# Sending the down products of two expert iterations together

## The chip, the cores and the metric

The kernel runs on one core of a Trainium2 chip, in one launch. The metric is device microseconds for the whole program, as a median over runs.

## What is computed

Two blocks in a row act on an image batch `x` of 4 x 32 x 32 x 64. Each adds a mixing part and a feed-forward part to its input:

```
x = x + L0_conv(ln(x))       # spherical-harmonic convolution
t = t + L0_ffn(ln(t))        # 16 experts, top 2 of 16 gates
x = x + L1_conv(ln(x))       # 3x3 convolution with sign-scaled weights
t = t + L1_ffn(ln(t))        # router per image, 8 experts, layer norm

def _L0_ffn_ref(x, gate_w, gate_b, w1, w2, w3):
    logits = jnp.einsum('bsd,de->bse', x, gate_w) + gate_b
    top_probs, top_idx = jax.lax.top_k(softmax(logits), 2)
    dispatch = ...                      # two gates per token, the other 14 are zero
    hidden = silu(x @ w1[e]) * (x @ w2[e])          # for each expert e
    out = sum over e of (hidden @ w3[e]) * dispatch[e]
```

The change lies in `L0_ffn`. All 16 experts are computed for all tokens, and the gate is multiplied into the hidden values.

## The kernel before

The program is written engine by engine: each engine has its own stream of instructions in a fixed order, and semaphores join the streams. An instruction that waits holds up everything behind it on its engine.

The expert loop has 64 iterations: 4 groups of 1024 tokens (`cp`), and in each the 16 experts (`e`); `it = 16*cp + e`. An iteration has two halves of 512 tokens, units `u = 2*it` and `u = 2*it + 1`. One unit passes through the engines thus:

- PE, `hidden(it, half)`: two f16 matmuls for h1 (L639, L640), two for h2 (L643, L644). h1 has two PSUM banks, so L639 waits for the SiLU of unit u-2; h2 has three, so L643 waits for the t of unit u-3.
- ACT: SiLU of h1 (L960).
- DVE: t = h2 times SiLU (L1350). It waits until the gate product of unit u-4 has been made, since t has four buffers.
- POOL: the gate product (L1084), t times the row of gates that a DMA has spread over the partitions. Twelve of the 128 products are made by DVE (L1362, and two at L1356).
- PE, `down(it)`: both halves times w3[e] in f32 (L653), each half on 64 columns of the array, four matmul instructions in all. All 16 experts of a group add up in one PSUM bank, `yp`. `down(it)` waits for both gate products of its iteration.

Gate products have eight buffers: POOL's product of iteration `it` waits until `down(it-4)` is done (`y_done`).

On PE, iteration `it` sends `hidden(it, 0)`, `hidden(it, 1)`, and then `down(it - LAG)` with `LAG = 3`. Between the two halves stand other things at certain experts: in the later groups a convolution of the group before (`conv`, 27 or 36 matmuls at L605, at e = 1 and 15), transposes (`back` L592 at e = 5, `turn` L563 at e = 6 or 7 and at 13), gate logits (`gates` L570 at e = 8) and the turned gates (`turn_gates` L577 at e = 12). DVE's stream has layer norms, convolution sums and gate choices after its two t of an iteration: at e = 5 `add_experts` and `ln_a`, at e = 8 to 10 `gate_logits`, `gate_choice`, `gate_dense`, at e = 11 `split_low` (L1174), which `turn` at e = 13 waits for. ACT has squares, splits and PSUM copies after its two SiLU.

After the loop come the last downs, `conv(5)`, and the second block's feed-forward part.

Of the kernel before, what the change touches and what calls it, by code (L numbers as in the profile page):

```python
# [22 lines left out]
E0, HID = 16, 128  # L23
E1 = 8
PAIR = 8
NP_ = NT // PAIR
# [9 lines left out]
LAG = 3  # L36
# [47 lines left out]
def build(nc, t, out):  # L84
    ctx = ExitStack()
    with ctx:
# [288 lines left out]
        def gated(eng, u):  # L375

            eng.wait_ge(hid_ok, u - dve_units(u))
            if dve_units(u):
                eng.wait_ge(hid_dve, dve_units(u))
# [72 lines left out]
        def _(pe):  # L452
# [105 lines left out]
            def turn(u):  # L558

                pe.wait_ge(split_lo, split_use[u] + 1)  # L560
                m0_take(u)
                for j in range(PAIR):
                    last = nc.tensor.transpose(M0[:, j * P:(j + 1) * P], xs[:, j].rearrange("p a c -> p (a c)"), eye16[:, :])  # L563
                last.then_inc(m0_ready, 1)

            def gates(cp):
                pe.wait_ge(m0_free, m0_use[f"P{cp}"] + 1)
                m1_take(f"G{cp}")
                for j in range(PAIR):
                    last = mm(M1[:, j * 2 * E0:(j + 1) * 2 * E0], XT[cp % 2][:, j * P:(j + 1) * P],  # L570
                              gws[:, :, :].rearrange("p a e -> p (a e)"), start=True, stop=True)
                last.then_inc(m1_ready, 1)

            def turn_gates(cp):
                pe.wait_ge(gate_ok, cp + 1)
                m1_take(f"T{cp}")
                nc.tensor.transpose(M1[:, 0:P], gd[:, :, :].rearrange("p e t -> p (e t)"), eye[:, :]).then_inc(m1_ready, 1)  # L577

            def spread_gates(u):

                pe.wait_ge(m1_free, m1_use["T0"] + 1)
                for j in range(4):
                    row = 4 * u + j
                    last = mm(gb0[u][:, j * P:(j + 1) * P], eye[:, row:row + 1].to_broadcast([P, P]), gT[:, :], start=True, stop=True)
                last.then_inc(spread_ps, 1)

            def back(cp):

                pe.wait_ge(ysb_ok, cp + 1)
                m1_take(f"Y{cp}")  # L590
                for j in range(4):
                    last = nc.tensor.transpose(M1[:, j * P:(j + 1) * P], ysb[:, j * P:(j + 1) * P], eye[:, :])  # L592
                last.then_inc(m1_ready, 1)

            def conv(g):
                t0, n = cgroups[g]
                pe.wait_ge(m0_free, m0_use[f"X{min(t0 + n, NT - 1) // PAIR}"] + 1)
                if g == 0:
                    pe.wait_ge(edge_ok, 8)
                    pe.wait_ge(w_lo, S_CV + 1)  # L600
                m1_take(f"C{g}")
                for i in range(n):
                    for tap in range(TAPS):
                        dh, dw = divmod(tap, 3)
                        last = mm(M1[:, i * P:(i + 1) * P], XC[dw][:, t0 + i + dh, :],  # L605
                                  cvs[:, tap].rearrange("p a c -> p (a c)"), start=(tap == 0), stop=(tap == TAPS - 1))
                last.then_inc(m1_ready, 1)
# [24 lines left out]
            def hidden(it, half):  # L632
                cp, e = divmod(it, E0)
                u = 2 * it + half
                x = XT[cp % 2][:, half * CH:(half + 1) * CH]
                ws = slice(e * HID, (e + 1) * HID)
                if u >= 2:
                    pe.wait_ge(silu_ok, u - 1)
                mm(h1p[u % 2], w1s[:, 0, ws], x, start=True, stop=False)  # L639
                mm(h1p[u % 2], w1s[:, 1, ws], x, start=False, stop=True).then_inc(h1_ready, 1)  # L640
                if u >= 3:
                    pe.wait_ge(t_ok, u - 2)
                mm(h2p[u % 3], w2s[:, 0, ws], x, start=True, stop=False)  # L643
                mm(h2p[u % 3], w2s[:, 1, ws], x, start=False, stop=True).then_inc(h2_ready, 1)  # L644

            def down(it):

                cp, e = divmod(it, E0)
                gated(pe, 2 * it + 2)
                if e == 0 and cp:  # L650
                    pe.wait_ge(ysb_ok, cp)
                for half in range(2):
                    last = mm(yp[C * half:C * half + C, :], w3[:, e, :], hid[(2 * it + half) % HSL],  # L653
                              start=(e == 0), stop=(e == E0 - 1))
                last.then_inc(y_done, 1)
# [32 lines left out]
            for it in range(NP_ * E0):  # L688
                cp, e = divmod(it, E0)
                more = cp + 1 < NP_  # L690
                hidden(it, 0)
                if it == 1:
                    turn_gates(0)
                if cp >= 2 and e == 1:
                    conv(2 * cp - 3)
                if cp and e == 5:
                    back(cp - 1)
                if more and e == 6:
                    turn(f"P{cp + 1}")
                if not more and e == 7:  # L700
                    turn("L0")
                if more and e == 8:
                    gates(cp + 1)
                if more and e == 12:
                    turn_gates(cp + 1)
                if cp and e == 13:
                    turn(f"X{cp - 1}")
                if cp and e == 15:
                    conv(2 * cp - 2)
                hidden(it, 1)  # L710
                if it == 1:
                    spread_gates(0)
                    spread_gates(1)
                if it >= LAG:
                    down(it - LAG)
            down(NP_ * E0 - 3)
            conv(5)
            down(NP_ * E0 - 2)
            down(NP_ * E0 - 1)
# [62 lines left out]
        def _(act):  # L782
# [38 lines left out]
            def high_half(i):  # L821

                raw, out16 = wsplit[i]
                act.wait_ge(scale_ok, next(n + 1 for n, (_, end) in enumerate(batches) if i < end))
                acti(out16[0], raw, ACT.Copy, scale=sc[:, i:i + 1]).then_inc(w_hi, 1)
# [674 lines left out]
```

## Time and profile before

| | us |
|---|---|
| median of three runs | 373.79 (371.81, 373.79, 374.10) |
| the profiled execution | 372.42 |
| its span, first to last instruction | 370.3 |
| of which the expert loop, about | 88.5 to 302.6 |

Times in the profile are counted from the first instruction of the span. The profiled execution takes 2.1 us more than its span. A row of the timeline gives the start, the length, the engine and the line, what it writes and reads, how many instructions are merged into it, and in brackets how long the engine had been idle before it and which work ended that. A matmul's length holds its passage through the array, so matmuls that follow each other overlap in their lengths; their cost is the distance of their starts.

### The profile page before, as it was taken

What the parts mean: (1) busy time and instruction counts of PE and PEld (TensorE: products, weight loads), DVE (VectorE), ACT (ScalarE), POOL (GpSimd) and SP (SyncE); (2) the same over time, 40 slices, a digit from 0 to 9 for tenths busy, and PEclk for the clock granted to TensorE, in tenths of its full rate; (3) what the DMA queues carried; (4) which work ended last, traced back from release to release, by engine and by line L of the source; (5) the groups of instructions that cost most, each with busy time, mean ns of one, the idle gap of its engine ahead of it and who ended that gap; (6) DMA issues with size and microseconds to landing.
All of it is one profiled execution on the core that took longest, in us unless ns stands there. A gap on an engine that the chain in (4) does not pass through costs nothing.

```text
span 370.3 us, 8072 instructions
## 1 busy us (share of the span) xinstructions
PE 292.8 (79%) x3136; PEld 150.8 (41%) x3136; DVE 269.7 (73%) x515; ACT 193.4 (52%) x285; POOL 220.3 (59%) x193
## 2 busy tenths in 40 slices
PE   2573465965989989999899999999999987358940
PEld 2563465852423223333244332353333456354540
DVE  5872452768997978899848889747898456866496
ACT  2686451674547435455554455634555635346841
POOL 6860255020299578969677867874969940073063
PEclk9786596996999999999999999999999999857985
DMA  7875744000596176352294441393341000000002
GB/s 221 341 301 235 243 150 178 3 3 0 188 401 215 56 264 251 131 185 88 63 345 164 144 145 58 104 358 122 125 153 58 1 2 2 0 0 3 4 30 85
DMA packets 14845, 50.16 MB, mean 135 GB/s; under 512 B 2644, under 2 KB 3544, under 8 KB 13400
## 3 DMA queue, kind: packets, MB, share of 16 engines
q1 hardware_dynamic: 14808, 49.66, 37.5%
q8 instruction: 24, 0.39, 0.4%
q14 instruction: 13, 0.11, 0.1%
HBM read 48.34 MB, written 1.31 MB: 134 GB/s over the span
## 4 chain that ended last, share of the span: by engine, by line
PE 40%; DVE 16%; ACT 4%; issue 3%; DVEq 0%; ACTq 0%
PE PC L653 12%; PE PA L639 6%; PE PA L640 5%; PE PA L643 3%; PE PC L605 3%; PE PA L644 3%; DVE Wm L1350 2%; DVE stats L1155 2%; PE PC L643 2%; PE PC L644 1%; DVE stats L1162 1%; ACT Wm L960 1%; ACT regU L1020 1%; DVE stats L1156 1%; PE PC L563 1%
## 5 line engine op out<-in xcount | busy, mean ns | idle before, releaser
L1084 POOL TENSOR_TENSOR regL<-Wm 128x512 f32<-128x512 f32 x114 | 149.2, 1338 | 54.2 <-DMA Wm<-gate_rows 23.6
L960 ACT ACTIVATE Wm<-PA,inv 128x512 f32<-128x512 f32 x128 | 86.9, 687 | 84.9 <-PE PA L640 84.6
L1350 DVE SCALAR_TENSOR_TENSOR Wm<-PA,inv,Wm 128x512 f32<-128x512 f32 x86 | 62.9, 744 | 26.0 <-ACT Wm L960 22.9
L653 PE MATMUL PC<-regL,w 128*64 128x512 f32 x256 | 68.6, 617 | 2.8 <-ACT regL L914 2.8
L639 PE MATMUL PA<-regL,w1s 128*128 128x512 f16 x128 | 49.7, 388 | 0.4 <-ACT Wm L960 0.4
L640 PE MATMUL PA<-regL,w1s 128*128 128x512 f16 x128 | 49.1, 383 | 0.0
L1350 DVE SCALAR_TENSOR_TENSOR Wm<-PC,inv,Wm 128x512 f32<-128x512 f32 x42 | 31.2, 744 | 11.4 <-ACT Wm L960 10.5
L643 PE MATMUL PA<-regL,w2s 128*128 128x512 f16 x86 | 33.2, 386 | 3.4 <-DVE Wm L1350 3.4
L639 PEld LDWEIGHTS PA<-regL,w1s 128*128 128x128 f16 x128 | 12.7, 99 | 55.2 <-ACT Wm L960 44.3
L644 PE MATMUL PA<-regL,w2s 128*128 128x512 f16 x86 | 33.1, 385 | 0.0
L653 PEld LDWEIGHTS PC<-regL,w 128*64 128x64 f32 x256 | 12.9, 135 | 30.0 <-issue 22.1
L478 PE MATMUL PA<-eye_sb 128*128 128x128 f32 x88 | 14.9, 332 | 7.2 <-DMA tab<-in_table 7.2
L788 ACT ACTIVATE Wm<-Wm 128x512 f32<-128x512 f32 x12 | 7.5, 629 | 21.0 <-DVE Wm L1157 21.0
L563 PE MATMUL PC<-eye,xs 128*128 128x128 f16 x96 | 8.6, 242 | 11.7 <-POOL xs L1096 6.6
L478 PEld LDWEIGHTS PA<-eye_sb 128*128 128x128 f32 x88 | 13.7, 242 | 7.4 <-DMA tab<-in_table 7.2
L643 PE MATMUL PC<-regL,w2s 128*128 128x512 f16 x42 | 16.0, 380 | 0.8 <-DVE Wm L1350 0.8
L644 PE MATMUL PC<-regL,w2s 128*128 128x512 f16 x42 | 15.9, 379 | 0.0
L1184 DVE COPY regL<-PA 32x512 f32<-32x512 f32 x8 | 8.1, 1019 | 10.2 <-PE PA L494 10.2
L1043 POOL TENSOR_TENSOR stats<-stats,mhalf 128x8 f32<-128x8 f32 x9 | 14.8, 1644 | 0.7
L643 PEld LDWEIGHTS PA<-regL,w2s 128*128 128x128 f16 x86 | 8.5, 99 | 16.2 <-DVE Wm L1350 6.6
L640 PEld LDWEIGHTS PA<-regL,w1s 128*128 128x128 f16 x128 | 12.6, 99 | 5.3 <-issue 0.3
L1042 POOL TENSOR_SCALAR stats<-stats 128x8 f32<-128x8 f32 x9 | 2.5, 281 | 20.4 <-DVE stats L1162 20.1
(222 smaller groups left out, 541.3 us busy)
## 6 DMA issues: line engine op xcount, KB each, us to landing
Wm<-gate_rows SPq DMA_DIRECT2D x63, 512.0 KB, 4.6
Wm<-in_modes SPq DMA_DIRECT2D x8, 1024.0 KB, 8.0
Wm<-in_w SPq DMA_DIRECT2D x2, 1024.0 KB, 6.5
res<-in_x SPq DMA_DIRECT2D x4, 256.0 KB, 4.1
Wm<-in_pct_inv SPq DMA_DIRECT2D x1, 1024.0 KB, 7.1
out<-res SPq DMA_DIRECT2D x4, 256.0 KB, 2.5
Wm<-in_pct_fwd SPq DMA_DIRECT2D x1, 512.0 KB, 5.0
w<-in_w SPq DMA_DIRECT2D x1, 512.0 KB
```

The source lines that it names most:

```text
L478: mm(PA[:, 3 * CH:3 * CH + P], eye[:, :], eye[:, :], start=True, stop=True)
L563: last = nc.tensor.transpose(M0[:, j * P:(j + 1) * P], xs[:, j].rearrange("p a c -> p (a c)"), eye16[:, :])
L605: last = mm(M1[:, i * P:(i + 1) * P], XC[dw][:, t0 + i + dh, :], cvs[:, tap].rearrange("p a c -> p (a c)"), start=(tap == 0), stop=(tap == ...
L639: mm(h1p[u % 2], w1s[:, 0, ws], x, start=True, stop=False)
L640: mm(h1p[u % 2], w1s[:, 1, ws], x, start=False, stop=True).then_inc(h1_ready, 1)
L643: mm(h2p[u % 3], w2s[:, 0, ws], x, start=True, stop=False)
L644: mm(h2p[u % 3], w2s[:, 1, ws], x, start=False, stop=True).then_inc(h2_ready, 1)
L653: last = mm(yp[C * half:C * half + C, :], w3[:, e, :], hid[(2 * it + half) % HSL], start=(e == 0), stop=(e == E0 - 1))
L960: acti(ssb[u % 4], h1p[u % 2], ACT.Silu, scale=inv[:, S_W1:S_W1 + 1]).then_inc(silu_ok, 1)
L1043: nc.gpsimd.tensor_tensor(rstd[i], var[i], mhalf[:, :], ALU.pow).then_inc(ln_rs, 1)
L1084: nc.gpsimd.tensor_tensor(hid[u % HSL], tsb[u % 4], gbc[it % RING][:, half * CH:(half + 1) * CH], ALU.mult).then_inc(hid_ok, 1)
L1350: v.scalar_tensor_tensor(out=tsb[u % 4], in0=h2p[u % 3], scalar=inv[:, S_W2:S_W2 + 1], in1=ssb[u % 4], op0=ALU.mult, op1=ALU.mult).then_in ...
```

## The change

In an even iteration no down is sent. In each odd iteration from 3 on, `down(it-3)` is sent and right behind it `down(it-2)`. So the down of an even iteration stays where it was, three iterations later, and that of an odd iteration comes one iteration earlier, two iterations later. `down(61)`, which stood behind the loop, is now in iteration 63. The number of instructions is the same, and no other engine's stream is touched.

```diff
                 if it == 1:
                     spread_gates(0)
                     spread_gates(1)
-                if it >= LAG:
+                if it >= LAG and it % 2 == 1:
                     down(it - LAG)
-            down(NP_ * E0 - 3)
+                    down(it - LAG + 1)
             conv(5)
             down(NP_ * E0 - 2)
             down(NP_ * E0 - 1)
```

## Rows read from the trace of the kernel before

**Rows 1.** The page: matmul busy time, and the granted clock in 40 slices.

```profile
PE 292.8 (79%) x3136; PEld 150.8 (41%) x3136; DVE 269.7 (73%) x515; ACT 193.4 (52%) x285; POOL 220.3 (59%) x193
...
PEclk9786596996999999999999999999999999857985
```

**Rows 2.** The page's costliest groups: busy us, mean ns, idle before and releaser.

```profile
L1084 POOL TENSOR_TENSOR regL<-Wm 128x512 f32<-128x512 f32 x114 | 149.2, 1338 | 54.2 <-DMA Wm<-gate_rows 23.6
...
L1350 DVE SCALAR_TENSOR_TENSOR Wm<-PA,inv,Wm 128x512 f32<-128x512 f32 x86 | 62.9, 744 | 26.0 <-ACT Wm L960 22.9
```

**Rows 3.** Stretches: length, busy us of PE, PEld, DVE, ACT, POOL; clock, DMA.

```profile
119.60:135.10 15.50, 13.45 (x57) 3.93 (x56) 15.28 (x38) 6.41 (x11) 9.85 (x9) 1.00 0.34 118
135.10:158.20 23.10, 22.18 (x97) 7.47 (x97) 17.39 (x22) 12.56 (x19) 21.59 (x18) 1.00 0.61 226
158.20:183.10 24.90, 23.83 (x123) 8.11 (x119) 24.32 (x60) 12.88 (x22) 19.08 (x16) 1.00 0.28 94
...
219.60:236.40 16.80, 15.72 (x75) 5.02 (x75) 16.20 (x49) 8.04 (x14) 13.02 (x11) 1.00 0.14 42
236.40:265.90 29.50, 28.42 (x178) 11.83 (x178) 18.55 (x27) 15.39 (x23) 21.48 (x19) 1.00 0.56 201
265.90:276.40 10.50, 9.62 (x48) 3.14 (x47) 10.36 (x15) 5.45 (x8) 7.64 (x7) 1.00 0.53 186
```

**Rows 4.** Timeline of PE, iteration 18 and the start of 19.

```profile
146.06 0.39 PE L639 MATMUL PA<-regL,w1s 128*128 128x512 f16 x1
...
147.58 0.38 PE L644 MATMUL PA<-regL,w2s 128*128 128x512 f16 x1
147.89 1.08 PE L653 MATMUL PC<-regL,w 128*64 128x512 f32 x4
148.90 0.39 PE L639 MATMUL PA<-regL,w1s 128*128 128x512 f16 x1
```

**Rows 5.** Timeline of PE: two downs in a row, behind the loop.

```profile
297.40 1.94 PE L653 MATMUL PC<-regL,w 128*64 128x512 f32 x8
```

**Rows 6.** Timeline of PE's weight loads: those of the second of these downs.

```profile
298.31 0.14 PEld L653 LDWEIGHTS PC<-regL,w 128*64 128x64 f32 x2 [0.28 <-issue]
```

**Rows 7.** Timeline of ACT: the SiLU of iteration 18's first half.

```profile
146.71 0.69 ACT L960 ACTIVATE Wm<-PA,inv 128x512 f32<-128x512 f32 x1
```

**Rows 8.** Timeline of PE, in iterations 5, 13 and 56, where DVE releases it.

```profile
107.21 0.39 PE L643 MATMUL PC<-regL,w2s 128*128 128x512 f16 x1 [0.62 <-DVE Wm L1350]
...
107.74 1.08 PE L653 MATMUL PC<-regL,w 128*64 128x512 f32 x4
...
133.15 0.39 PE L643 MATMUL PA<-regL,w2s 128*128 128x512 f16 x1 [1.84 <-DVE Wm L1350]
...
274.51 0.39 PE L643 MATMUL PC<-regL,w2s 128*128 128x512 f16 x1 [0.20 <-DVE Wm L1350]
```

**Rows 9.** Timeline of PE, iteration 29 with its transposes, and 30's start.

```profile
181.67 0.61 PE L563 MATMUL PC<-eye,xs 128*128 128x128 f16 x8
182.12 0.38 PE L639 MATMUL PA<-regL,w1s 128*128 128x512 f16 x1
...
184.09 0.39 PE L639 MATMUL PA<-regL,w1s 128*128 128x512 f16 x1
```

**Rows 10.** Timeline of DVE, in iterations 27, 40 and 53.

```profile
179.75 1.38 DVE L1174 TENSOR_TENSOR xs<-xh,xs 128x512 f16<-128x512 f32 x1
...
219.59 0.75 DVE L1350 SCALAR_TENSOR_TENSOR Wm<-PC,inv,Wm 128x512 f32<-128x512 f32 x1 [0.59 <-ACT Wm L960]
...
265.24 0.75 DVE L1350 SCALAR_TENSOR_TENSOR Wm<-PC,inv,Wm 128x512 f32<-128x512 f32 x1 [0.55 <-ACT Wm L960]
```

**Rows 11.** Timeline of POOL: second product of iterations 3 and 55, four of 15 and 16.

```profile
107.58 1.27 POOL L1084 TENSOR_TENSOR regL<-Wm 128x512 f32<-128x512 f32 x1
...
276.99 1.73 POOL L1084 TENSOR_TENSOR regL<-Wm 128x512 f32<-128x512 f32 x1
...
140.61 4.95 POOL L1084 TENSOR_TENSOR regL<-Wm 128x512 f32<-128x512 f32 x4
```

## The prediction

> **What bounds the kernel now.** I read the page first: PE is the busiest engine, DVE next, and the granted clock is full through the whole expert loop [rows 1], so the clock is no term of the sum. Then I cut the loop into stretches [rows 3]. They are of two kinds, and the argument rests on that. In four of the six shown, DVE is busy 96 to 99% (15.28 of 15.50, 24.32 of 24.90, 16.20 of 16.80, 10.36 of 10.50): it has layer norms and gate choices between its products, and what PE saves there only lengthens PE's wait. In the other two (17.39 of 23.10, 18.55 of 29.50) DVE is busy 63 to 75% and PE sets the pace. Last I read the timelines at the borders, because a change that moves work on PE acts where one engine hands the lead to the other.
>
> **What a down costs alone, and what as the second of two.** In an iteration that PE bounds, the starts go 146.06, 147.58 (the eighth matmul) and 148.90 (the next iteration) [rows 4]. Seven steps take 1.52, so a step is 0.217, and 148.90 - 147.58 - 0.217 = 1.105 us is what a down adds. Of a second down there is a direct row: behind the loop two follow each other, and the eight instructions take 1.94 where four take 1.08 [rows 5, 4]. The second costs 0.86. A pair therefore saves 1.105 - 0.86 = 0.245 us, and two iterations take 2 x 2.84 - 0.245 = 5.43 instead of 5.68. There are 31 pairs in the loop, of which the last (downs 60 and 61) stood back to back before: 30 new ones, 7.35 us if all of it lay on the path.
>
> The second down's weight loads start inside the first's matmuls, at 298.31 with the stream running from 297.40 to 299.34 [rows 6, 5]. The Trainium skill, in "TensorE: Matmul & The Clock Gate", Part 3 (what overlaps and what doesn't), says that a weight load overlaps matmuls in flight only when the row groups differ; here both downs use all 128 rows. By that rule the two pairs of loads, 0.14 each, would stand free and the second down would cost 0.86 + 0.28 = 1.14, so that a pair saved nothing. The row decides for 0.86; the rule is a rival below.
>
> **What may be late inside the pair of iterations.** Without a down between them, an odd iteration follows the even one 1.105 earlier. Now its h1 starts 1.50 after the SiLU it needs has ended (148.90 against 146.71 + 0.69) [rows 4, 7]: 0.39 is left, enough. ACT's other work comes behind the two SiLU of an iteration, and what it delays is needed only after the pair. POOL makes four products in 4.95 [rows 11], under 5.43.
>
> **The sum goes by stretches.** The clock below is the shift of the new kernel against the old one, positive when late, taken at the moment that hands the lead over. Two effects beside the 0.245 count. Where DVE releases PE in an odd iteration, both downs are still to be sent, and before one had been sent while PE would wait anyway: the second, 0.86, is new on the path. Where DVE takes over in an odd iteration, PE gets there without the down that the even iteration used to send: 1.105 early.
>
> 1. Start. PE is released in iteration 5, at 107.21, and sends its down at 107.74 [rows 8]. Now it sends a pair there: +0.86. The second needs the product of iteration 3, which ends at 107.58 + 1.27 = 108.85 [rows 11], 0.25 after the second could start at 108.60; with 0.02 for the release that is +0.27. One pair later (iteration 7) -0.245. Sum +0.88 when DVE takes over in iteration 8 with the gate logits. The waits for products in iteration 3 are covered, since iteration 4 and 5 wait for DVE.
> 2. Release at 133.15 in iteration 13 [rows 8]: +0.86. Pairs in 15, 17, 19, 21, 23: -1.23. DVE is already full from 158.2 [rows 3], but the first half of iteration 24 is an even one, and the next gate logits stand behind it. Net -0.37.
> 3. Release in iterations 28 and 29. PE now reaches the transposes of 29 without a down before them, and waits for L1174, which ends at 179.75 + 1.38 = 181.13 [rows 10]. Load 0.05 later and first transpose 0.21 after that: 181.39 instead of 181.67 [rows 9]. From there 0.45 to L639, three steps to L644, 2.18 for the pair (1.32 + 0.86): 184.67 against 184.09, +0.58. Pairs in 31 to 39: -1.23. DVE is idle until ACT's SiLU just before the gate logits of 40 (219.59) [rows 10], so PE's shift passes on. Net -0.65.
> 4. The same release in 45: +0.58. Pairs in 47, 49, 51: -0.74. DVE takes over in iteration 53, odd, idle until then for the SiLU (265.24) [rows 10]: -1.105. Net -1.26.
> 5. Release in 56, an even iteration, at 274.51 [rows 8]: nothing new. The pair in 57 could send its second down at 277.68, but the product of iteration 55 ends at 276.99 + 1.73 = 278.72 [rows 11]: +1.10. Pairs in 57, 59, 61: -0.74. Iteration 62 sends no down, and 63 has the same two as before: -1.105. Net -0.74.
>
> Together +0.88 - 0.37 - 0.65 - 1.26 - 0.74 = -2.14 us. The profiled execution took 372.42, so it becomes 370.28. The three runs lie at 371.81, 373.79 and 374.10; with the profiled one their mean is 373.03, and their median is 1.37 above the profiled. I give 373.03 - 2.14 = 370.9. What follows the loop starts on the last t and the last downs and moves with them.
>
> **Bounds.** The saving of a pair lies between nothing and 0.245. The waits for late products (0.27 and 1.10) lie between nothing, if POOL gets ahead, and about 1.1 in each stretch. The release terms (0.86, 0.86, 0.58, 0.58) lie between nothing, if PE catches up while DVE is still behind, and these values. All gains without the costs reach 7.35 and a little more by the early take-overs.
>
> **Rivals.**
>
> *The whole saving arrives.* DVE's stretches are not hard limits: DVE's work starts earlier by what PE saved, and releases wait less. For it: even there PE's busy share is 87 to 96% [rows 3]. Against it: DVE at 98%. 30 x 0.245 = 7.35, giving 365.7. Chance 0.26, from there up to 369.3.
>
> *POOL becomes the bound (slower).* Its product takes 1.338 on the mean [rows 2], with starts 1.24 apart at best; but some take 1.73 [rows 11]. DVE and POOL now work in bursts together. If half the products take the long form, four need 4 x (1.24 + 1.73)/2 = 5.94; before, two iterations took 5.68. 0.26 more in each of some 16 pairs that PE bounds now is +4.2, giving 377.2. It decides from a mean step of 5.43/4 = 1.36 on, and is slower than before from 1.42 on. Against it: 1.24 is the step where PE bounds. Chance 0.13.
>
> *The pair saves nothing.* Inside the loop the second down's loads stand free, two times 0.14 [rows 6], and it costs 1.14: the sum is (1.14 + 0.27) + 1.14 + 0.86 + (0.86 - 1.105) + (1.10 - 1.105) = +3.2, giving 376.2, within 1%. Against it the row of 1.94 [rows 5]. Chance 0.05. The rule that the Trainium skill states, above, would lead to this one.
>
> *The forecast*: 0.56, own range 368.5 to 373.
>
> **How the numbers follow.** About 1%, 3.7 us, is what a measurement of this kernel can tell from no change. Faster: nearly all of the first rival and 0.04 of the forecast, 0.28. Slower: the POOL rival and 0.01 of the forecast, 0.14. Within 1%: 0.58. The range leaves out the outer half of the first rival and the outer half of the POOL one: 366.5 to 375.5.
>
> **What would show it.** In the changed profile: rows of L653 with eight instructions and 1.94 (right) or 2.2 (the pair saves nothing). In stretches between 135 and 158, two iterations 5.43 apart. Iteration 14 should start 0.88 + 0.86 = 1.74 later than before, iteration 32 some 0.8 later, and the loop should end some 2.1 earlier. PE's waits for L1084 in front of second downs should appear in iterations 3, 5 and 57 and hardly elsewhere; if they stand in most pairs, POOL is the bound. It is wrong if DVE's stretches shorten, or if POOL's products lengthen.

## The result: 0.9% slower, and the profile after

The changed kernel takes 377.45 us as a median of nine runs (374.64 to 380.76), the kernel before 373.35 (371.65 to 375.04). The ratio is 1.0089, 95% interval 1.0058 to 1.0120. One of the nine runs (380.76) was in a slower state; such runs are left out of the ratios and of the mean spans, here and below. The profiled execution takes 377.45 with a span of 374.2, against 372.42 and 370.3.

The page of the kernel after: busy times, granted clock in 40 slices, and one of the costliest groups (they answer to [rows 1, 2]).

```profile
PE 289.5 (77%) x3136; PEld 155.9 (42%) x3136; DVE 274.2 (73%) x515; ACT 192.4 (51%) x285; POOL 220.4 (59%) x193
...
PEclk9785598986999989999999999999999999857995
...
L1084 POOL TENSOR_TENSOR regL<-Wm 128x512 f32<-128x512 f32 x114 | 149.2, 1338 | 59.2 <-DMA Wm<-gate_rows 24.9
```

PE is busy 3.3 us less than in [rows 1], so some of its saving is there. POOL's product has the same mean, 1338 ns [rows 2]. But DVE, whose stream was not touched, is busy 4.5 us longer. And the clock has a new notch in the slice at 131 to 140 us.

PE's waits of the kernel after, by line and releaser (total, times, longest):

```profile
PE PA L643 <- DVE Wm L1350: 5.4, 5, 3.0
...
PE PC L605 <- DVE res L1304: 2.8, 3, 1.3
...
PE PC L653 <- POOL regL L1084: 1.5, 4, 0.6
...
PE PC L605 <- ACT regG L922: 1.1, 3, 0.4
```

The same view of the kernel before:

```profile
PE PA L643 <- DVE Wm L1350: 3.4, 4, 1.8
...
PE PC L605 <- DVE res L1304: 0.6, 3, 0.3
```

The waits for POOL's products are small, as forecast. The largest new waits are those of the convolutions (L605): 0.6 became 2.8 + 1.1 = 3.9. The wait at L643 grew from 3.4 to 5.4.

Where did the time go? The table takes the start of PE's first L639 in an iteration (at 56 the start of DVE's t, 270.50 before and 274.59 after; at the loop's end that of the transposes at L592, 304.34 and 308.23), after minus before, less the 0.16 by which the profiled loop already started later. It cuts where the sum of the prediction, its ledger by stretches, cuts.

| stretch | forecast | measured |
|---|---|---|
| to iteration 12 | +0.88 | +0.71 |
| 12 to 24 | -0.37 | +1.96 |
| 24 to 40 | -0.65 | +0.73 |
| 40 to 56 | -1.26 | +0.53 |
| 56 to the loop's end | -0.74 | -0.20 |
| sum | -2.14 | +3.73 |

Each of the last four stretches is off by 0.5 to 2.3. The rows show three causes.

**The convolutions wait.** Timeline of PE after, in iterations 31 and 33:

```profile
189.49 0.38 PE L644 MATMUL PC<-regL,w2s 128*128 128x512 f16 x1
190.25 1.12 PE L605 MATMUL PC<-cvs,regG 128*128 128x128 f16 x17 [0.38 <-ACT regG L922]
...
197.48 0.38 PE L644 MATMUL PA<-regL,w2s 128*128 128x512 f16 x1
199.13 1.67 PE L605 MATMUL PC<-cvs,regG 128*128 128x128 f16 x27 [1.27 <-DVE res L1304]
```

Timeline of ACT after, the last shifted copy, and of DVE after, the sums of the previous convolution:

```profile
189.20 0.99 ACT L922 ACTIVATE regG<-PC 128x992 f16<-128x992 f16 x1
```

```profile
197.32 0.75 DVE L1350 SCALAR_TENSOR_TENSOR Wm<-PC,inv,Wm 128x512 f32<-128x512 f32 x1
197.99 0.48 DVE L1303 SCALAR_TENSOR_TENSOR res<-PC,inv,res 128x256 f32<-128x256 f32 x1
198.50 0.48 DVE L1304 SCALAR_TENSOR_TENSOR res<-PC,inv,res 128x256 f32<-128x256 f32 x1
```

Timeline of PE before, iteration 33:

```profile
195.28 0.38 PE L644 MATMUL PA<-regL,w2s 128*128 128x512 f16 x1
195.82 1.67 PE L605 MATMUL PC<-cvs,regG 128*128 128x128 f16 x27 [0.16 <-DVE res L1304]
```

The convolution of iteration 33 needs a PSUM bank, which DVE frees at the end of L1304, behind the last t of iteration 32. A step of PE is 0.217, so the convolution could start at 197.48 + 0.217 = 197.70 and starts at 199.13: 1.44 of wait, where it was 195.82 - 195.50 = 0.32. The down of iteration 32 used to fill this time; now it comes behind. In iteration 31 the convolution waits 190.25 - 189.71 = 0.54 for a copy on ACT, before 0.0. The pattern stands at 33 and 49 (1.12 more each) and at 31, 47 and 63 (0.54 each): 3.86 in all.

**The clock fell in iteration 13.** Timeline of PE after:

```profile
130.69 0.38 PE L640 MATMUL PA<-regL,w1s 128*128 128x512 f16 x1
134.04 0.61 PE L643 MATMUL PA<-regL,w2s 128*128 128x512 f16 x1 [2.96 <-DVE Wm L1350]
134.44 0.63 PE L644 MATMUL PA<-regL,w2s 128*128 128x512 f16 x1
135.00 3.02 PE L653 MATMUL PC<-regL,w 128*64 128x512 f32 x8
137.96 0.39 PE L639 MATMUL PA<-regL,w1s 128*128 128x512 f16 x1
```

Stretches after (columns as in [rows 3]):

```profile
134.00:137.50 3.50, 3.46 (x10) 0.90 (x10) 1.96 (x3) 0.00 (x0) 3.39 (x3) 0.54 0.98 357
137.50:161.00 23.50, 22.57 (x104) 8.42 (x100) 18.25 (x24) 12.42 (x19) 20.16 (x17) 1.00 0.55 193
```

The idle time before L643 grew from 1.84 [rows 8] to 2.96, since no down stands in front of it now. Behind it the granted clock is 0.54 on the mean of 3.5 us, so nearly all of that stretch ran at the lower level of 1.2 GHz, and the pair takes 3.02 instead of 1.94. Iteration 14 starts 2.40 later against 12, not 0.86: 1.5 for the clock.

**DVE's work grew where it takes the lead.** Timeline of DVE after, in iterations 22 and 23, and POOL's products around it (seven merged):

```profile
161.99 0.97 DVE L1156 TENSOR_SCALAR stats<-stats 128x8 f32<-128x8 f32 x1
162.99 1.71 DVE L1157 TENSOR_TENSOR Wm<-res,stats 128x512 f32<-128x512 f32 x1
```

```profile
154.59 9.56 POOL L1084 TENSOR_TENSOR regL<-Wm 128x512 f32<-128x512 f32 x7
```

The same two timelines of the kernel before:

```profile
160.34 1.03 DVE L1156 TENSOR_SCALAR stats<-stats 128x8 f32<-128x8 f32 x1
161.41 0.69 DVE L1157 TENSOR_TENSOR Wm<-res,stats 128x512 f32<-128x512 f32 x1
```

```profile
151.80 9.54 POOL L1084 TENSOR_TENSOR regL<-Wm 128x512 f32<-128x512 f32 x7
```

Before, POOL's row of products ended at 161.34 and L1157 started at 161.41: 0.69. After, L1157 starts at 162.99 while the products run to 164.15, and ends at 164.70, 0.55 after them: 1.71. In the view of groups by form, the rows of L1156, L1157, L1169, L1174 and L1362 sum to 67.2 us before and 72.3 after. The Trainium skill, "SBUF — State Buffer", in the section on who interferes with whom, says that a DVE operation with two inputs in SBUF and a GpSimd operation that reads SBUF use one pair of ports as an exclusive lock, so that one waits until the other is through. The rows of L1157, which has two such inputs, agree with it. L1156 reads one tensor and is long in both kernels (0.97 and 1.03). The last group of runs tests what POOL has to do with either.

### The profile page after: what moved, and what is told of

It reads as the page before. It is cut to its first block, busy times and chain, and to the rows that moved or that the text cites. A ratio compares the mean times of both kernels' runs of the same rounds, so it can differ in the third digit from the quotient of the medians.

```text
span 374.2 us, 8072 instructions
## 1 busy us (share of the span) xinstructions
PE 289.5 (77%) x3136; PEld 155.9 (42%) x3136; DVE 274.2 (73%) x515; ACT 192.4 (51%) x285; POOL 220.4 (59%) x193
## 4 chain that ended last, share of the span: by engine, by line
PE 34%; DVE 19%; ACT 6%; issue 5%; DVEq 0%; POOL 0%; ACTq 0%; POOLq 0%
PE PC L653 11%; PE PA L639 5%; PE PA L640 4%; DVE Wm L1350 3%; PE PC L605 3%; PE PA L643 2%; PE PA L644 2%; ACT Wm L960 2%; DVE stats L1155 1%; DVE xs L1174 1%; PE PC L643 1%; ACT regG L922 1%; PE PC L644 1%; DVE stats L1162 1%; ACT regU L1020 1%
## 5 line engine op out<-in xcount | busy, mean ns | idle before, releaser
L1084 POOL TENSOR_TENSOR regL<-Wm 128x512 f32<-128x512 f32 x114 | 149.2, 1338 | 59.2 <-DMA Wm<-gate_rows 24.9
L653 PE MATMUL PC<-regL,w 128*64 128x512 f32 x256 | 64.2, 616 | 4.4 <-ACT regL L914 2.8
L639 PE MATMUL PA<-regL,w1s 128*128 128x512 f16 x128 | 49.4, 386 | 0.4 <-ACT Wm L960 0.4
L643 PE MATMUL PA<-regL,w2s 128*128 128x512 f16 x86 | 33.4, 388 | 5.4 <-DVE Wm L1350 5.4
L653 PEld LDWEIGHTS PC<-regL,w 128*64 128x64 f32 x256 | 15.6, 138 | 38.5 <-issue 21.6
L639 PEld LDWEIGHTS PA<-regL,w1s 128*128 128x128 f16 x128 | 12.7, 100 | 34.6 <-issue 22.3
L643 PE MATMUL PC<-regL,w2s 128*128 128x512 f16 x42 | 15.9, 380 | 1.4 <-DVE Wm L1350 1.3
L1362 DVE TENSOR_TENSOR regL<-Wm 128x512 f32<-128x512 f32 x12 | 16.0, 1332 | 0.8 <-DMA Wm<-gate_rows 0.4
L643 PEld LDWEIGHTS PA<-regL,w2s 128*128 128x128 f16 x86 | 8.5, 99 | 18.6 <-DVE Wm L1350 9.2
L605 PE MATMUL PC<-cvs,regG 128*128 128x128 f16 x207 | 12.6, 219 | 3.9 <-DVE res L1304 2.8
```

The source lines that it names most:

```text
L1084: nc.gpsimd.tensor_tensor(hid[u % HSL], tsb[u % 4], gbc[it % RING][:, half * CH:(half + 1) * CH], ALU.mult).then_inc(hid_ok, 1)
L1362: v.tensor_tensor(hid[u % HSL], tsb[u % 4], gbc[it % RING][:, half * CH:(half + 1) * CH], ALU.mult).then_inc(hid_dve, 1)
```

## The experiments

**Convolutions out of the way.** In iterations 31, 33, 47 and 49 the convolution is sent behind the pair instead of between the two halves, in the changed kernel and, as a control, in the kernel before.

```diff
-                if cp >= 2 and e == 1:
-                    conv(2 * cp - 3)
...
-                if cp and e == 15:
+                if not more and e == 15:
                     conv(2 * cp - 2)
...
                     down(it - LAG + 1)
+                if cp >= 2 and e == 1:
+                    conv(2 * cp - 3)
+                if cp and more and e == 15:
+                    conv(2 * cp - 2)
```

> The changed kernel, with the convolutions of iterations 31, 33, 47 and 49 moved from between the two halves to behind the pair of downs. Theory 1 (the convolutions wait because the odd iteration comes 1.1 us earlier): their waits of 0.54, 1.44, 0.54 and 1.44 us, of which 0.32 twice was there before, go: some 3.3 us less than the changed kernel, ratio to before about 1.000. Theory 2 (those waits only take the place of other waits, the loss comes from the release in iteration 13 and the clock): the waits go but the loop ends as late, ratio about 1.009.

> The kernel before, with the same four convolutions moved behind the down of their iteration. A control: before, the convolutions of 33 and 49 waited 0.32 each, those of 31 and 47 not at all. Theory 1 (they are late only in the changed kernel): 0 to 0.7 us less, ratio 0.998 to 1.000. If the place behind the down is better in itself: 0.995 or less.

The changed kernel goes to 0.999 [0.995, 1.003], its mean span from 374.05 to 370.95. The control stays at 1.0007 [0.9975, 1.0038], with a mean span of 370.86 against 371.51 of the kernel before beside it: by itself the move is worth some 0.65 at most, which is what the two old waits of 0.32 come to. Timeline of PE in iteration 33 of the moved version:

```profile
197.39 1.94 PE L653 MATMUL PC<-regL,w 128*64 128x512 f32 x8
199.26 1.68 PE L605 MATMUL PC<-cvs,regG 128*128 128x128 f16 x27
```

The pair covers the wait. So the convolutions' waits are the largest part of the loss, some 2.5 to 3 us of it: 3.1 between the mean spans, of which the control gains up to 0.65 as well.

**The clock kept up.** Matmuls on the identity, into a PSUM bank that is free then, fill PE's wait in iteration 13: 24, then 13, in the changed kernel, 8 in the kernel before; and in one more run 8 behind the loop, in a wait for DVE of 1.74. The computation needs none of them.

```diff
+                if u == 27:
+                    for _ in range(13):
+                        mm(PC[:, 2 * CH:2 * CH + P], eye[:, :], eye[:, :], start=True, stop=True)
                 if u >= 3:
                     pe.wait_ge(t_ok, u - 2)
```

> The changed kernel, with 24 matmuls of the identity into an unused PSUM bank in front of the wait for DVE in iteration 13, which keep PE at work for 2.6 of the 3.1 us. Adds work that the computation doesn't need. If the granted clock fell because of that wait: the two downs at 135.0 take 1.94 instead of 3.02 us, and iteration 14 starts about 1.4 us earlier (136.6 instead of 137.96); 1.4 us less than the changed kernel, ratio to before about 1.005. If the fall has another cause, the granted clock is again at half in some stretch there and the ratio stays at 1.009.

> The changed kernel with 13 added matmuls of the identity in front of the wait in iteration 13 (26 instructions of 0.112 us, 2.9 us, inside the wait of 3.13 us; 24 of them had taken 5.5 us and made the release late by 2). Adds work that the computation doesn't need. Theory 1: no half clock there, the pair takes 1.94 instead of 3.02 us, iteration 14 starts 1.36 us earlier against iteration 10 than in the changed kernel (16.31 less 1.36, 14.95 us after it), the time falls by about 1.4 us, ratio about 1.005. Theory 2, the fall is passed on to no one since DVE sets the pace soon after: iteration 14 is earlier, but iteration 30 is not, ratio 1.009.

> A control: the kernel before with 8 added matmuls of the identity in front of the wait in iteration 13 (1.8 us inside its wait of 2.0). Adds work that the computation doesn't need. Its profile showed full clock there without them. Theory 1 (the fall of the clock comes only with the changed kernel's longer wait): ratio 1.000 within 0.003. Theory 2 (the added matmuls help in any kernel): 0.996 or less.

> A control for the controls: the kernel before with the 8 added matmuls (work that the computation doesn't need) at another place, behind the loop in front of the transposes of L1, where PE waits 1.80 us anyway, instead of in iteration 13. With the matmuls in iteration 13 the kernel before took 0.9945 of its time, and 1.3 of the 2.1 us lay outside the span of its instructions (1.85 us instead of 3.2). If filling the wait in iteration 13 is what helps: ratio 1.000 here, 3.2 us outside the span. If any 8 added matmuls do it, by something outside the span: about 1.85 us outside the span and a ratio of 0.996 or so.

With 24 the filling took 5.52, longer than the wait: 1.0071 [1.0040, 1.0102]. The pair took 1.94, so the clock stayed up, but the time tells nothing of the price. With 13, PE in iterations 13 and 14 (the added lines shift the numbers: L656 is L653):

```profile
130.43 3.06 PE L643 MATMUL PC<-eye_sb 128*128 128x128 f32 x26
...
134.11 1.94 PE L656 MATMUL PC<-regL,w 128*64 128x512 f32 x8
135.98 0.39 PE L639 MATMUL PA<-regL,w1s 128*128 128x512 f16 x1
```

The pair is back at 1.94; from iteration 10 to 14 it is 14.80, not 16.31, so the clock cost 1.5 in the profiled execution. The ratio is 1.0027 [0.9989, 1.0064], lower than expected. The mean span fell by only 0.7, from 374.05 to 373.32, and the time outside the span fell too. The kernel before with 8 of them surprised: 0.9945 [0.9914, 0.9976] where no change was expected. About half of it lies outside the span: run time less span was 1.84 on the mean against 3.06, and the span 369.78 against 370.93. Behind the loop they give 0.9957 [0.9928, 0.9985], as expected, with no gain in the span (371.28 against 371.17). So filled kernels are compared by their spans. Why a few matmuls shorten what lies outside the span stays open.

**Both repairs together.** The changed kernel with moved convolutions and 13 matmuls, twice, and the kernel before with moved convolutions and 8 matmuls.

> The changed kernel with both repairs: the convolutions of iterations 31, 33, 47 and 49 behind the pair, and the 13 added matmuls in front of the wait in iteration 13 (work that the computation doesn't need). Theory 1, both losses are on the path and add up: 3.3 + 1.4 less than the changed kernel, ratio to before about 0.996. If one hides the other: 0.999 as with the convolutions alone.

> A control: the kernel before, one down in each iteration, with both repairs (the four convolutions behind the down, and the 8 added matmuls in front of the wait in iteration 13, which the computation doesn't need). It differs from the kernel with pairs and both repairs (0.991 in its first timing) by the pairs alone. Theory 1 (with the two losses repaired, the pairs bring what the loop then shows, 1.3 us and more): ratio 0.999 to 1.001. Theory 2 (the repairs alone made that gain): 0.991 to 0.995.

> The changed kernel with both repairs once more, in more rounds and beside the two controls on the same chip. Theory 1: again 0.991 to 0.996, and below the control with both repairs and single downs by 0.005 or so. If the first timing was a lucky one: 0.997 to 1.000.

With pairs 0.9909 [0.9872, 0.9946] and 0.9949 [0.9917, 0.9981]; with single downs 0.9954 [0.9922, 0.9987]. Spans, timed side by side: 369.41 with pairs, 370.17 without. The repaired kernel is faster than both kernels of the change, but single downs with the same repairs are faster than the kernel before too, as the second of the two theories had it. What pairs add is 0.8 us of span (95% interval about -0.4 to 2.0), which the runs cannot tell from nothing. Of 30 new pairs at 0.245, most is still missing.

**Other places for the pairs.** Pairs in the even iterations; single downs around the first release; and pairs only in ten chosen iterations (the one in 63 is old), away from convolutions and releases.

```diff
-                if it >= LAG and it % 2 == 1:
+                if it >= LAG and it % 2 == 0:
                     down(it - LAG)
-                    down(it - LAG + 1)
+                    if it % E0 != 2:
+                        down(it - LAG + 1)
+                if it % E0 == 3:
+                    down(it - LAG)
```

> Pairs in even iterations instead of odd ones (the two downs of it-3 and it-2 at the end of each even iteration from 4 on; the first down of a group stays alone, since it waits for the copy of the group before it in iteration 3, 19, 35, 51). Theory 1, the place of the pair decides: PE is released by DVE in odd iterations 13, 29 and 45, where now no down is left to send, and the convolutions of iterations 31, 33, 47, 49, 63 stand behind a pair, so that their bank and their copy are ready. Then the ledger by stretches, with 0.245 us less for each pair, gives about 5 us less than the kernel before: ratio about 0.987, between 0.982 and 0.993. Theory 2, sending two downs together or one of them an iteration earlier costs in itself (POOL's products late, bursts): ratio about 1.009 as in the changed kernel, at best 1.003.

1.0055 [1.0023, 1.0087], between the 0.987 and the 1.009 of the two theories. The loop's convolutions no longer wait, but PE now meets a late DVE in iteration 28, and there the clock falls (0.53 from 178.9 to 182.5):

```profile
177.85 0.33 PE L577 MATMUL PC<-eye_sb,gd 128*128 128x128 f32 x1 [2.08 <-DVE gd L1288]
...
178.97 3.63 PE L653 MATMUL PC<-regL,w 128*64 128x512 f32 x8
```

```diff
-                if it >= LAG and it % 2 == 1:
+                if it >= LAG and (it % 2 == 1 or it % E0 in (12, 14)):
                     down(it - LAG)
-                    down(it - LAG + 1)
+                    if it % E0 not in (11, 12, 13, 14):
+                        down(it - LAG + 1)
```

> The changed kernel, with one down in each of the iterations 11 to 14 of every group, as before the change; all other pairs stay. Theory 1 (release in 13, 29, 45 with two downs to send, and the fall of the granted clock after the longer wait in 13): 0.86 + 1.36 + 2 x 0.58 come back, less 0.49 for the pairs of iterations 59 and 61: 2.9 us less than the changed kernel, ratio to before about 1.001; iteration 14 starts at about 135.6 to 135.8 instead of 137.96, and the pair's place shows full clock. Theory 2 (the release terms are hidden anyway and the convolutions are all): not under 1.007.

1.0031 [0.9991, 1.0070]. Iteration 14 starts at 135.50 at the full clock, as expected, but the 0.86 of the second down is only due later: iteration 16 has it. The convolutions of 33 and 49 still wait, and iteration 63 starts 2.9 late.

```diff
+PAIRS = (15, 17, 19, 21, 35, 37, 51, 59, 61, 63)
...
-                if it >= LAG and it % 2 == 1:
+                if it in PAIRS:
                     down(it - LAG)
                     down(it - LAG + 1)
+                elif it >= LAG and it - 1 not in PAIRS:
+                    down(it - LAG)
```

> Pairs only where PE sets the pace and nothing else is late: in iterations 15, 17, 19, 21, 35, 37, 51, 59 and 61 (and 63 as before); in all others one down, three iterations later, as before. So DVE's release in 13, 29, 45 finds one down to send, the convolutions of 31, 33, 47, 49 come when they did, and no down is sent earlier in iterations 3, 5, 55, 57. Theory 1 (0.245 us for each pair are real, and all else was the loss): up to 9 x 0.245 = 2.2 us less than the kernel before, ratio 0.994 to 0.997. Theory 2 (the pair's saving is taken back by DVE's stretches whatever is done): ratio 1.000.

1.0004 [0.9963, 1.0046], where nine new pairs should give 2.2 us. The one convolution that waits longer is that of iteration 63, which starts 0.54 late, and the clock stays full through the loop, so the causes above explain at most a quarter of it.

**What takes the savings back.** In the kernel before and in the one with ten chosen pairs, POOL's products become 32 columns long, first in iterations 18 to 23, then in all from 8 on. The other 480 columns keep what an earlier product left there, so the kernel leaves that part of the gate products out. PE's work, its waits for products and all semaphores stay.

```diff
+                    n = 32 if 18 <= it < 24 else CH
-                    nc.gpsimd.tensor_tensor(hid[u % HSL], tsb[u % 4], gbc[it % RING][:, half * CH:(half + 1) * CH],
+                    nc.gpsimd.tensor_tensor(hid[u % HSL][:, 0:n], tsb[u % 4][:, 0:n], gbc[it % RING][:, half * CH:half * CH + n],
                                             ALU.mult).then_inc(hid_ok, 1)
```

> The kernel before; POOL makes its gate products of iterations 18 to 23 for 32 columns only (the other 480 keep what an earlier iteration left there), so that POOL and DVE hardly work at the same time from the t of iteration 18 to the release in 24. It is the measure for the next kernel. Theory A (DVE's operations with two inputs in SBUF and POOL's products exclude each other): L1174 of this stretch takes 0.69 instead of 0.89, L1156 about 0.1 to 0.3 instead of 1.03. Theory B (DVE is simply full there): durations as before.

> The kernel of the ten selected pairs with the same short products. With full products four pairs had saved 1.02 by the start of iteration 23 and nothing of it was left at the start of 25. Theory A (what was saved went into DVE operations that waited for POOL's product to end: L1157 took 1.71 instead of 0.69): they take their short form in both kernels, and the start of 25, against that of 15, comes 0.5 to 1.0 earlier than in the kernel before with short products. Theory B (DVE is full there, whatever POOL does): 0.0 to 0.1 earlier.

> The kernel before; POOL makes all gate products from iteration 8 on for 32 columns only. The measure for the next kernel. The loop is shorter by what DVE's operations lose to POOL in the stretches that DVE fills: the rows of L1156, L1157, L1169, L1174 and L1362 of the loop come to some 10 us over their short forms, of which a part lies on the path: span 363 to 369 by theory A, 370 to 371 by theory B.

> The kernel of the ten selected pairs (nine new ones) with the same short products from iteration 8 on. Theory A: the savings of the nine pairs, 9 x 0.245 = 2.2, are no longer taken back by DVE's waits for POOL, and the mean span is 1.2 to 2.2 under that of the kernel before with short products. Theory B: 0 to 0.5 under it, as with full products (0.18).

The ratios to the kernel before are 1.0006 [0.9966, 1.0046] without and 0.9997 [0.9961, 1.0033] with the ten pairs, short in 18 to 23; and 0.9831 [0.9772, 0.9890] and 0.9813 [0.9730, 0.9895], all short. With and without the ten pairs the times differ by less than the noise, so what they are worth is read from the profiles.

From PE's starts of iterations 15, 23, 25 and 63 in the timelines:

| | 15 to 23 | 15 to 25 | 15 to 63 |
|---|---|---|---|
| before | 24.61 | 30.50 | 156.02 |
| ten pairs | 23.60 | 30.50 | 155.96 |
| before, short in 18 to 23 | 24.61 | 30.50 | 155.64 |
| ten pairs, short in 18 to 23 | 23.60 | 29.47 | 154.08 |
| before, all short | 24.62 | 30.50 | 152.19 |
| ten pairs, all short | 23.60 | 29.47 | 149.89 |

With full products four pairs save 1.01 by iteration 23, and by 25 it is gone. With short products the 1.03 stays. That products are done sooner is not the reason: in the kernel before, 15 to 25 takes 30.50 with short products as with full ones. From 15 to 63 nine pairs save 2.30 in the all-short profiles, which is 9 x 0.245 and a little more. Not all of it reaches the end: 0.5 goes to the convolution of 63, and the two profiled spans, 365.9 and 364.9, differ by 1.0. The mean spans, 364.85 and 363.62, differ by 1.2, but they are of four runs each, and without one run of 360.3 they would be alike; so the gain over the whole program is not shown by the times. DVE with short products in 18 to 23 and ten pairs, at the same place as above (L1160 is L1156, L1161 is L1157):

```profile
161.67 0.17 DVE L1160 TENSOR_SCALAR stats<-stats 128x8 f32<-128x8 f32 x1
161.88 0.69 DVE L1161 TENSOR_TENSOR Wm<-res,stats 128x512 f32<-128x512 f32 x1
```

0.17 and 0.69 stand where 0.97 and 1.71 stood. So it is the exclusion of DVE and POOL that takes the savings back in 23 to 25: an earlier PE brings DVE's operations forward into POOL's products, and they take longer beside these. That the same holds in the later stretches rests on the 2.30 of one pair of profiles.

The kernel before with short products in 18 to 23 holds one more surprise. Its order up to there is the old one, and still the clock fell, after an idle time of 1.84:

```profile
133.38 0.39 PE L643 MATMUL PA<-regL,w2s 128*128 128x512 f16 x1 [1.84 <-DVE Wm L1351]
...
135.16 0.61 PE L639 MATMUL PA<-regL,w1s 128*128 128x512 f16 x1
```

Of the six profiles in which the old order runs unfilled through iteration 14, two show this fall (the other is the kernel with the matmuls behind the loop); of the two with pairs there and no filling, both do. So the 1.5 is a price of the profiled pair of executions; between the medians it is partly in both kernels.

## Why the prediction missed

370.9 was forecast, 377.45 came: 6.5 more, and 1.95 above the range. By its steps:

- **A pair saves 0.245: right.** Iterations 16 and 18 after start 5.43 apart, as worked out, where PE sets the pace:

```profile
143.38 0.39 PE L639 MATMUL PA<-regL,w1s 128*128 128x512 f16 x1
...
148.81 0.39 PE L639 MATMUL PA<-regL,w1s 128*128 128x512 f16 x1
```

- **The pair saves nothing: this rival fell.** Eight instructions take 1.94 in the loop too. The rule in the Trainium skill's "TensorE: Matmul & The Clock Gate", Part 3, which speaks against an overlap of these weight loads, does not hold for these rows.
- **"The clock is no term of the sum": wrong.** A full clock in the profile before was read as a property of the kernel. It was that of one execution, in which a wait of 1.84 happened to leave the clock alone. The change lengthened this very wait, as the ledger itself said (the down in front of it goes), and the step did not ask what a longer wait does. 1.5 of the profiled difference. The Trainium skill, "TensorE: Matmul & The Clock Gate", Part 1 (the clock gate), says that the gate's monitor runs free of the program, so that one kernel meets it differently from run to run; that two of the six profiles show the fall and four do not agrees with it.
- **"What may be late inside the pair of iterations": wrong, and the largest miss.** The step looked at h1's SiLU, at POOL, and called ACT's other work not needed before the pair. It left out the convolutions that PE sends inside odd iterations: their shifted copy on ACT and their bank on DVE. The chain from the last h2 of iteration 32 to the end of L1304 takes 198.98 - 196.62 = 2.36 after (195.67 - 193.30 = 2.37 before); PE used to arrive 2.2 after that h2, and now 1.1. 3.86 in the profile, some 2.5 to 3 in the mean spans.
- **The ledger's hand-overs: half right.** The costs were as forecast: +0.71 at the start (0.88), and behind the release in 13 the second down on the path. The gains were not. Iteration 24 was to be 0.245 better than 22 and was 0.60 worse. In iteration 53 DVE was to start 1.105 early, but L1169 took 1.42 instead of 0.70 during POOL's products, and DVE's shift only fell from 4.61 (266.57 against 261.96) to 3.98 (269.89 against 265.91). The release of 56, an even iteration, was to bring nothing new. But DVE had also released PE in 55, and now it does so there alone (275.39), where the second down is on the path: 56 starts 0.87 later against that release, and the delay of 0.38 by the wait in 56 is gone in exchange. The ledger took DVE's durations as fixed; they depend on where POOL's products lie.
- **The late product of iteration 55: right in kind, too large in size.** The second down starts 282.86 - 281.35 = 1.51 after the first, 0.65 more than 0.86, where 1.10 was forecast (the forecast's own times, 278.72 + 0.02 - 277.68, give 1.06):

```profile
281.35 1.08 PE L653 MATMUL PC<-regL,w 128*64 128x512 f32 x4
282.86 1.08 PE L653 MATMUL PC<-regL,w 128*64 128x512 f32 x4 [0.43 <-POOL regL L1084]
```

- **"POOL becomes the bound": fell, though its 377.2 lies near the result.** Products kept their mean of 1338 ns, and PE waited 1.5 in all for them. POOL did act, but on DVE.

The terms add up for the profiled pair: forecast -2.14, convolutions +3.86, clock +1.5, hand-over in 22 to 24 +0.85 (0.60 + 0.245) give +4.1; measured +3.73. The rest, some -0.3, is a sum of smaller terms of both signs: the start -0.17, the late product -0.45, and the other hand-overs together some +0.3. The ratio, 3.3 us, is less than the 3.9 between the spans of the two profiles. The clock's fall, which the profile before lacks, is in some executions of the old order too and may account for it.

## What to carry over

When a change takes work out of an iteration, list every wait in the iteration that now comes earlier, those of other streams that share the engine too (banks to be freed, copies to be made), not only the data of the main chain. Before you carry a saving across a hand-over, ask what the next engine's operations collide with if they start earlier: here DVE's layer-norm operations run into POOL's products. A longer wait of PE can have a second price, the clock behind it (both profiles with 2.96 show it, and two of six with 1.84 to 1.86); and one profile with a full clock does not show that the kernel always has it.

## What the chip showed that was not expected

- The exclusion is large in DVE's busy time, and may be dear in time. Short products shorten the kernel before by 6.3 us of span (364.85 against 371.11) with the same PE work; how much of that comes from products that are merely done sooner was not separated. The page of that run:

```profile
PE 293.6 (80%) x3136; PEld 152.7 (42%) x3136; DVE 253.1 (69%) x515; ACT 193.0 (53%) x285; POOL 117.6 (32%) x193
```

DVE's work is the same, and its busy time falls by 16.6 [rows 1]: by that much its instructions took longer beside full products, and the page counts this as busy. Part of DVE's full stretches [rows 3], on which the prediction rested, was this.

- After an idle time of 1.84 to 1.86 in iteration 13 the clock stayed up in four profiles of the old order and fell in two.
- Eight to 24 added matmuls, in the loop or behind it, brought the time outside the span from about 3.1 to 1.8 to 2.2.
